# Convolution taps spread by TensorE and folded by VectorE, four value projections moved into the attention block, and three drives moved to GpSimd

**Trace summary.** One profiled execution on the slowest core, in us unless ns is written; L12 is line 12 of the kernel. 1 busy time (PEld: TensorE's weight loads), 2 busy tenths in 40 slices (PEclk: granted clock), 3 DMA queues, 4 the chain that ended last, 5 costly groups with the idle time before them and its releaser, 6 DMA issues. The chain is left out here.

```text
span 430.7 us, 5291 instructions; the slowest of 8 cores (426.8 to 430.7 us)
## 1 busy us (share of the span) xinstructions
PE 374.8 (87%) x1646; PEld 248.0 (58%) x1646; DVE 342.1 (79%) x375; ACT 273.7 (64%) x632; POOL 297.3 (69%) x192
## 2 busy tenths in 40 slices
PE   8737998998998998988998976996999989888696
PEld 3424565565565565545665664864666657556375
DVE  1179989999999999989999999944657665575914
ACT  3498499498598598579489586452664557325423
POOL 0289899999999999999999999652434344311300
PEclk9976999999999999999999998999999999999989
DMA  5577197299399694592373491006100000000000
GB/s 152 147 191 207 43 253 214 56 200 312 81 240 288 226 264 99 140 265 88 86 270 87 133 257 54 2 0 200 46 0 2 0 2 2 0 2 0 1 2 24
DMA packets 21923, 49.91 MB, mean 116 GB/s; under 512 B 3044, under 2 KB 11080, under 8 KB 21896
## 3 DMA queue, kind: packets, MB, share of 16 engines
q1 hardware_dynamic: 21896, 49.58, 41.9%
HBM read 48.98 MB, written 0.59 MB: 115 GB/s over the span
## 5 line engine op out<-in xcount | busy, mean ns | idle before, releaser
L295 POOL TENSOR_TENSOR hs<-hs,Cb 128x960 f32<-128x960 f32 (+1 forms) x96 | 181.2, 1929 | 11.9 <-DVE hs L584 9.6
L753 PE MATMUL psY<-hs,eye 128*128 128x320 f32 (+1 forms) x512 | 142.0, 427 | 1.6 <-POOL hs L295 1.6
L584 DVE TENSOR_TENSOR_SCAN hs<-dA,psB 128x960 f32<-128x960 f32 (+1 forms) x72 | 130.3, 1836 | 0.6 <-ACT dA L434 0.6
L753 PEld LDWEIGHTS psY<-hs,eye 128*128 128x128 f32 x512 | 97.9, 193 | 40.9 <-POOL hs L295 4.8
L434 ACT ACTIVATE dA<-dt,A 128x319 f32<-128x319 f32 x184 | 86.3, 546 | 0.0
L564 DVE TENSOR_TENSOR psB<-Bb,psV 128x960 f32<-128x960 f32 (+1 forms) x70 | 67.6, 994 | 0.1
L959 POOL TENSOR_TENSOR pr<-pr,rinv 128x512 f32<-128x512 f32 x32 | 33.4, 1044 | 47.6 <-DVE rinv L1428 47.5
L283 POOL TENSOR_TENSOR dB<-Bb,dtu 128x960 f32<-128x960 f32 x24 | 53.8, 2242 | 0.0
L584 DVE TENSOR_TENSOR_SCAN hs<-psB,dB 128x960 f32<-128x960 f32 x24 | 51.5, 2148 | 2.1 <-issue 1.7
L1294 ACT ACTIVATE pr<-at_S,nmax 128x256 f32<-128x256 f32 x64 | 29.7, 473 | 19.4 <-DVE nmax L1422 19.4
L701 PE MATMUL psP<-xn,big 128*128 128x320 f32 x128 | 36.3, 436 | 6.4 <-issue 4.3
(11 more groups left out here) (188 smaller groups left out, 528.2 us busy)
## 6 DMA issues: line engine op xcount, KB each, us to landing
Bb<-bc_rows SPq DMA_DIRECT2D x38, 480.0 KB, 7.2
Cb<-bc_rows SPq DMA_DIRECT2D x30, 480.0 KB, 12.5
Cb<-bc_rows SPq DMA_DIRECT2D x10, 384.0 KB, 9.2
big<-in_cw SPq DMA_DIRECT2D x4, 512.0 KB, 8.5
Bb<-bc_rows SPq DMA_DIRECT2D x7, 160.0 KB, 8.9
wq<-in_wq SPq DMA_DIRECT2D x2, 512.0 KB, 10.2
wo<-in_wo SPq DMA_DIRECT2D x2, 512.0 KB, 12.3
Cb<-bc_rows SPq DMA_DIRECT2D x6, 160.0 KB, 13.4
```

What stands on the lines that cost most here:

```text
L295: nc.gpsimd.tensor_tensor(hs[:, r, 0:n, t0:], hs[:, r, 0:n, t0:], Cb[:, U % 2, n0:n0 + n, t0:], ALU.mult).then_inc(z_done, 1)
L584: nc.vector.tensor_tensor_scan(hs[:, (U * NP + i) % HRING, 0:n].rearrange("p n t -> p (n t)"), decays, drive, 0.0, ALU.mult, ALU.add).then ...
L753: last = nc.tensor.matmul(psY[:, t0:T], eye[:], hs[:, (U * NP + i) % HRING, m, t0:], start=False, stop=(n0 + m == NS - 1))
```

**Starting point.**

| | before |
|---|---|
| median of 3 runs (lowest to highest) | 431.76 us (430.96 to 432.01) |
| the profiled execution's own time | 432.51 us |
| its span on the slowest core (all cores) | 430.7 us (426.8 to 430.7) |
| busy on that core: TensorE matmuls | 374.8 us, 87% |
| VectorE | 342.1 us, 79% |
| GpSimd | 297.3 us, 69% |
| ScalarE | 273.7 us, 64% |
| VectorE busy, 60 to 100 and 100 to 150 us | 39.68 of 40, 49.80 of 50 us |
| VectorE and GpSimd busy, 150 to 200 us | 47.33 and 50.00 of 50 us |
| TensorE and VectorE busy, 270 to 280 us | 10.00 and 10.00 of 10 us |
| TensorE and VectorE busy, 280 to 290 us | 9.98 and 4.85 of 10 us |
| TensorE busy, 290 to 300 and 320 to 360 us | 6.34 of 10, 38.31 of 40 us |

**Computes.**

```python
xz = jnp.einsum('bsd,ed->bse', x, ip_w)            # input projection; x is the rmsnorm of h
xi, z = jnp.split(xz, 2, axis=-1)
conv = jax.lax.conv_general_dilated(xt, cw[:, None, :], (1,), [(DC_ - 1, 0)], feature_group_count=DI_) + cb[:, None]
xi = silu(conv)                                    # 4 taps, 256 channels
dt, Bm, Cm = jnp.split(jnp.einsum('bse,fe->bsf', xi, xp_w), ...)
dt = softplus(dt @ dtp_w.T + dtp_b)
dA = jnp.exp(dt[..., None] * A)                    # "decay"
dBu = dt[..., None] * Bm[:, :, None, :] * xi[..., None]   # "drive"
h = dA * h + dBu ; y = sum over the 16 states of h * C    # a scan over 320 positions
y = (y + xi * Dp) * silu(z) ; h = h + y @ op_w.T
```

**Modification.**

1. The taps come as one row of 4 KB for each layer, on one partition. TensorE spreads a row over 128 partitions by a product with a row of ones into the PSUM tile psB, and VectorE folds all four layers from there, before its work of the first step. Of the warming products of TensorE at the start (`keep_warm`), four fall away. The gate halves of the projection weights of layers 1 to 3 are loaded later than the others.
2. The four units of the value projection of the first sequence go from TensorE's and ScalarE's last scan step to the first heads of the attention block.
3. GpSimd makes the drive of piece 3 in the last two steps and of piece 8 in the last one, and the orders on GpSimd, ScalarE and TensorE are fitted to that.

```diff
...
 SELECTED = (0, 1, 5)
-DVE_PIECES = tuple(i for i in range(NP) if i not in POOL_PIECES)
-NPOOL, NDVE = len(POOL_PIECES), len(DVE_PIECES)
+LAST_POOL_PIECES = {STEPS - 2: (2, 3, 4, 10), STEPS - 1: (2, 3, 4, 8, 10)}
+BY_POOL = [U * NP + i for U in range(STEPS) for i in LAST_POOL_PIECES.get(U, POOL_PIECES)]
+BY_DVE = [n for n in range(STEPS * NP) if n not in BY_POOL]
...
         yg = sb("yg", [P, NH, T])
+        rows = [hs[32 * (l % 2):32 * (l % 2) + 1, 5 - l // 2 * 2:7 - l // 2 * 2].rearrange("p r n t -> p (r n t)")[:, 0:DC * DI]
+                for l in range(L)]
         w1, w2, pre = hs[0:CD, HRING - 1, 0, 0:P], hs[:, HRING - 1, 1, 0:P], hs[:, HRING - 1, 2, 0:B * SC]
...
                 sp.dma_start(dst, src).then_inc(small_in, 16)
+            for l in range(L):
+                sp.dma_start(rows[l], dram["cw"](l)).then_inc(taps_in, 16)
             sp.dma_start(ip[:, 0, 0:DI], dram["ip"][0][:, 0:DI]).then_inc(front_in[0], 16)
-            sp.dma_start(cw[:, 0], dram["cw"](0)).then_inc(front_in[0], 16)
             sp.dma_start(ip[:, 0, DI:], dram["ip"][0][:, DI:]).then_inc(z_in, 16)
-
-            def front_weights(l):
-                for dst, src in ((ip[:, l], dram["ip"][l]), (cw[:, l], dram["cw"](l))):
-                    sp.dma_start(dst, src).then_inc(front_in[l], 16)
...
             sp.dma_start(H[:, 1, SC:T], dram["xT"][:, 1]).then_inc(x_in[1], 16)
-            front_weights(1)
-            front_weights(2)
+            for l in range(1, L):
+                sp.dma_start(ip[:, l, 0:DI], dram["ip"][l][:, 0:DI]).then_inc(front_in[l], 16)
             for f in range(STEPS):
                 spread(f)
+                if f == 0:
+                    for l in range(1, L):
+                        sp.dma_start(ip[:, l, DI:], dram["ip"][l][:, DI:]).then_inc(gates_in, 16)
                 if f + 1 < L:
-                    if f + 1 > 2:
-                        front_weights(f + 1)
                     proj_weights(f + 1)
...
-            def fold(l):
-
-                pool.wait_ge(front_in[l], 16 * 2)
-                nc.gpsimd.tensor_tensor(cw[:, l], ip[:, l, 0:DI].unsqueeze(1).broadcast_to([P, DC, DI]), cw[:, l],
-                                        ALU.mult).then_inc(folded, 1)
-
             def skip_weights(l):
...
-            pool.wait_ge(folded, 1)
-            fold(1)
-            for h in range(NH):
-                times_u(0, h)
-            fold(2)
             pool.wait_ge(small_in, 16 * 2)
...
             skip_weights(1)
+            for h in range(NH):
+                times_u(0, h)
             for U in range(STEPS):
...
                 drive(U, 2)
+                if by_pool(U, 3):
+                    drive(U, 3)
                 if U > 0:
                     times_u(U, 1)
-                times_c(U, 0)
+                if not by_pool(U, 3):
+                    times_c(U, 0)
                 if U == 0:
...
                 drive(U, 4)
+                if by_pool(U, 3):
+                    times_c(U, 0)
                 for i in range(2 if U == 0 else 1, 7):
                     times_c(U, i)
+                if by_pool(U, 8):
+                    drive(U, 8)
                 if U % B == 0 and 2 <= U // B + 1 < L:
-                    if U // B + 1 > 2:
-                        fold(U // B + 1)
                     skip_weights(U // B + 1)
...
                 act.wait_ge(proj_evac, U * NU + U_DT + h + 1)
-                if i in POOL_PIECES:
+                if by_pool(U, i):
...
                                          scale=QSCALE).then_inc(heads_evac, 1)
-                elif n < 8:
+                else:
                     nc.scalar.activation(k0[:, 2 * n - 8:2 * n - 6, :].rearrange("p a s -> p (a s)"), src,
-                                         ACT.Copy).then_inc(heads_evac, 1)
-                else:
-                    nc.scalar.activation(v0[:, (n - 8) // 2, n % 2 * BANK:(n % 2 + 1) * BANK], src,
                                          ACT.Copy).then_inc(heads_evac, 1)
...
                 f = U + 1
-                for i in (3, 5, 6, 2, 7, 8):
+                for i in (5, 6, 2, 3, 7, 8) if by_pool(U, 3) else (3, 5, 6, 2, 7, 8):
                     decay(U, i)
...
                 decay(f, 1)
-            for i in (3, 5, 6, 2, 7):
+            for i in (5, 6, 2, 3, 7):
                 decay(STEPS - 1, i)
...
             residual(STEPS - 2)
-            decay(STEPS - 1, 8)
             fin_deviation(0)
...
             fin_out()
+            decay(STEPS - 1, 8)
             for n in range(4):
...
             decay(STEPS - 1, 10)
-            for n in range(4, NQKV):
+            for n in range(4, NQK):
                 heads_out(n)
...
+            def fold(l):
+
+                dve.wait_ge(taps_spread, l + 1)
+                dve.wait_ge(front_in[l], 16)
+                nc.vector.tensor_tensor(cw[:, l], ip[:, l, 0:DI].unsqueeze(1).broadcast_to([P, DC, DI]),
+                                        psB[l % 2][:].rearrange("p (k e) -> p k e", e=DI), ALU.mult).then_inc(folded, 1)
+
             def gate(U, h):
...
             dve.wait_ge(small_in, 16 * 2)
-            dve.wait_ge(front_in[0], 16 * 2)
-            nc.vector.tensor_tensor(cw[:, 0], ip[:, 0, 0:DI].unsqueeze(1).broadcast_to([P, DC, DI]), cw[:, 0],
-                                    ALU.mult).then_inc(folded, 1)
+            fold(0)
             dve.wait_ge(consts_set, 1)
             normalise(0)
+            for l in range(1, L):
+                fold(l)
             spread_out(0)
...
                     gate(U - 1, 1)
-                if U > 0:
+                if U > 0 and not by_pool(U, 3):
                     drive(U, 3)
...
                     gate(U, 0)
-                drive(U, 8)
+                if not by_pool(U, 8):
+                    drive(U, 8)
                 drive(U, 9)
...
                 for _ in range(n):
-                    nc.tensor.matmul(psB[1][:, 0:BANK], data[:, 0:P], data[:, 0:BANK], start=True, stop=True)
+                    nc.tensor.matmul(psY[:], data[:, 0:P], data[:, 0:BANK], start=True, stop=True)
+
+            def spread_taps(l):
+
+                if l >= 2:
+                    pe.wait_ge(folded, l - 1)
+                lo = 32 * (l % 2)
+                for b in range(2):
+                    last = nc.tensor.matmul(psB[l % 2][:, b * BANK:(b + 1) * BANK], ones[lo:lo + 1, :],
+                                            rows[l][:, b * BANK:(b + 1) * BANK], start=True, stop=True)
+                last.then_inc(taps_spread, 1)
...
             nc.tensor.matmul(psP[1][:, 0:B * SC], w2, pre, start=True, stop=True).then_inc(pre_mm, 1)
-            keep_warm(2)
+            pe.wait_ge(small_in, 16 * 2)
+            pe.wait_ge(taps_in, 16 * L)
+            spread_taps(0)
             pe.wait_ge(pre_act, 2)
...
             pe.wait_ge(zero_set, 1)
-            pe.wait_ge(small_in, 16 * 2)
...
                     pe.wait_ge(z_in, 16)
+                elif f == B:
+                    pe.wait_ge(gates_in, 16 * (L - 1))
                 nc.tensor.matmul(bank[:, t0:T], ip[:, f // B, DI + h * P:DI + (h + 1) * P], xn[:, DC - 1 + t0:],
...
                     pe.wait_ge(heads_evac, n - 1)
-                if n < 8:
-                    w = (wq, wk)[n // 4]
-                    for i in range(2):
-                        c = (n % 4 * 2 + i) * P
-                        last = nc.tensor.matmul(psP[n % 2][:, i * S:(i + 1) * S], w[:, c:c + P], XN[:, fb],
-                                                start=True, stop=True)
-                else:
-                    t, half = (n - 8) // 2, n % 2
-                    last = nc.tensor.matmul(psP[n % 2][:], XN[:, fb, t * P:(t + 1) * P],
-                                            wv[:, half * BANK:(half + 1) * BANK], start=True, stop=True)
+                w = (wq, wk)[n // 4]
+                for i in range(2):
+                    c = (n % 4 * 2 + i) * P
+                    last = nc.tensor.matmul(psP[n % 2][:, i * S:(i + 1) * S], w[:, c:c + P], XN[:, fb],
+                                            start=True, stop=True)
                 last.then_inc(heads_done, 1)
...
             rms(0)
-            keep_warm(2)
+            spread_taps(1)
             in_x(0, 0)
             in_x(0, 1)
+            spread_taps(2)
             x_proj(0)
...
             in_z(0, 1)
+            spread_taps(3)
             dt_proj(0, 0)
...
             pe.wait_ge(eye_in, 16)
+            pe.wait_ge(folded, L)
             for g in SELECTED:
...
                     rms(f)
-                    reduce(U, 0)
+                    if not by_pool(U, 3):
+                        reduce(U, 0)
                     in_x(f, 0)
                     in_x(f, 1)
+                    if by_pool(U, 3):
+                        reduce(U, 0)
                     reduce(U, 1)
...
                         reduce(U, NG + g)
-                        project(2 * g + 3)
-                        project(2 * g + 4)
-            project(NQKV - 1)
```

(63 more changed lines are left out.)

**Forecast.** It took VectorE to bound the scan part, TensorE the last step and nearly the attention block. Terms +1.0 − 3.4 − 2.5 − 3.8 + 2.5 = −6.2 us gave 426.0 us, range 422.5 to 429.5.

**Effect.** The edit cost 2.0% of the run time.

The changed kernel is slower. Two of its four timed executions, at 455.34 and 456.13 us, had one of the chip's two dies slowed and are left out, and all comparisons here use undisturbed executions only. The other two took 440.35 and 440.53 us, and the ratio to the kernel before is 1.0195 (95% interval 1.0146 to 1.0244), about +8.5 us.

What follows compares the result with a forecast made beforehand.

Steps and rivals of the forecast that it cites:

- start: rows instead of broadcast, three more spreads: Kernel start: taps there about 1 us earlier, 2 us charged for three more TensorE spreads; net 1 us lost.
- GpSimd's folds gone: Scan part: 2.4 us come back from layer 3's fold, about 1 us more from the early ones.
- three drives to GpSimd: Last two scan steps: three drives leave VectorE, 3.3 us, counted as 2.5 us gained.
- four value units to the attention block: Scan part's end gains 3.8 us; in the attention block two units fit idle time, two cost 2.5 us.
- The rival that was named: Start and last scans: low-clock spreads (5.6 us or more), value units return whole, GpSimd's drives late; about 434 us; slower 0.05.

**Why the prediction was wrong.**

The prediction was 426.0 us, faster; measured were 440.4 us, slower by 1.95% (1.46 to 2.44). **The main cause is the start of the kernel: the first scan begins at 34.58 us instead of 25.38 us, +9.2 us, and 6.6 us of this come from TensorE's running much of it at the lower of its two clock levels (1.2 instead of 2.4 GHz). It fell to that level, or stayed at it, while busy with products that use one row of its array.** With the same products spread over all 128 rows, and nothing else changed but the zeroing that this needs, the first scan began 6.6 us earlier and the kernel took 433.5 instead of 440.4 us. The second cause is the move of piece 3's drives (one in each of the last two steps) to GpSimd, with the orders that came with it: with the three moved drives back on VectorE it took 435.3 us, and with both repairs 427.8 us, 0.95% (0.61 to 1.29) less than before the change.

Term by term:

| term | predicted | measured | from |
|---|---|---|---|
| start: rows instead of broadcast, three more spreads | +1.0 | +9.2 | first scan 25.38 to 34.58 us, mean of cores; 6.6 of it the clock |
| GpSimd's folds gone | −3.4 | −3.65 | intervals 33.40 to 31.83, 33.67 to 31.79, and 0.2 |
| three drives to GpSimd | −2.5 | +5 to +6 | mean spans 436.6 and 431.5 us, drives moved or not; with repaired spreads 430.4 and 424.2 |
| four value units to the attention block | −3.8 + 2.5 | −3.6 + 0.3 | 29.86 to 26.26 us, 135.53 to 135.85 us |

- **The start: the failed step.** The prediction priced a spread at 1.88 us, like two warming products, charged 2 us for three more of them, and took a one-row product for as good as a full one. The first did take 1.95 to 2.3 us on the six cores where TensorE had risen at about 6 us; then, on every core, the next took 3.8 us and the sixteen first projection products 6.1 to 7.6 us instead of 4.6. On core 3 TensorE was busy 10.00 of 10 us from 10 to 20 us at a granted clock of 0.51; before the change it was 1.00 at 8.82 us busy. The Trainium skill, TensorE: Matmul & The Clock Gate, Part 1, says that the clock depends on "how busy the PE has been recently", with the levels 1.2 and 2.4 GHz. The two levels agree with these durations (3.8 and 1.9 us for the same four instructions). How busy the profile says TensorE is did not foretell the level here, by the numbers of core 3. That the change also took away full-array warming products was not priced at all. The other 2.6 us of the start are, as read from the traces, the work and order of spreads and folds: the early rows of taps did bring the first projection products forward, by 0.5 us with full-row spreads (the prediction had 1), but two spreads of 1.88 us and the last fold stand between the products of the first step. So the start cost 2.6 us, and not 1.0, even with the clock repaired.
- **The rival that was named was the right one in kind, too small in size.** The prediction's other side spoke of spreads at a lower clock for "5.6 us or more" and of 434 us. But 5.6 us is three spreads at the higher level's 1.88 us; at the lower level's 3.8 us they are over 11. It also missed that the slow clock stretches what follows in the start, not the spreads alone, and it looked for the cost of the drives at the last scans, not at the norm.
- **The folds: right.** GpSimd was full, its fold of 2.42 us came back as a wait of VectorE; all intervals from step 1 to step 6 are now 31.8 us, like those of the kernel before that held no fold.
- **The drives: wrong in sign.** The prediction counted VectorE's saved time and asked only whether GpSimd had gaps. But with the drive its decay also changes place: a VectorE piece's decays go to a ring in SBUF, made ahead; a GpSimd piece's decays go to the PSUM bank of an earlier scan and must wait for it. ScalarE works in order. With the drive back it made the decays of piece 3 ahead of a wait for a scan; now it waited first and made them after it, ahead of the square for the next norm. So ScalarE waited 2.23 us (0.60 with the drives back), TensorE 3.13 us for the square (1.09), VectorE 1.95 us for the norm (none). TensorE also no longer had the sum of piece 0 to do between the square and the projection products. Then these products took 7.58 us instead of 4.55, at a granted clock of 0.59 instead of 1.00, and in the last step the final norm came 3.1 us late. With the spreads over all rows and only the drive of piece 8 moved, the kernel took 0.9892 of the time before, with none moved 0.9905: the whole cost is piece 3's. How much of it is ScalarE's late decays, how much the later sum of piece 0 and how much the clock that fell behind the waits was not separated.
- **The values: right in sign, its cost too high.** The last step was bound by TensorE, and 3.8 us were counted, 3.6 came. In the attention block two of the units filled a time in which TensorE waited for the first softmax (2.92 us idle before, 1.01 after), and their evictions lay where ScalarE waited too (3.16 us idle before, 1.57 after): in all 0.3 us, not 2.5. That the other two units, a little later, cost so little was not looked into.

Both gains that the prediction saw were real, −7 us together; they were covered by 9.2 and 5 to 6 us that it had at +1.0 and −2.5.

**What to carry to other kernels.**

A product of TensorE with one row can cost more than its own time: here it took the usual time when the clock was up, but the clock did not stay up (or come up) with it. Where one stands in a stretch that the kernel waits for, give it all rows (a selector with zeros), which repaired it here; warming products beside it are another way to try, not tried here. Check the duration of equal products, not the busy share. Before work moves to a less loaded engine, ask what moves with it: which buffer its other operand is in, what it must wait for there, and what stands behind that wait on an engine that works in order. The same work for TensorE was nearly free here (0.3 us) where it waited for a softmax, and at full price (3.6 us) at the end of a stage that it limits.

**What the hardware showed that was not expected.**

- TensorE, almost without a gap in its work, fell from the higher to the lower level on six cores, and did not rise on the other two, when groups of four instructions with one row (1x512) were its main work; with 128 rows it stayed or rose: 1.88 against 3.78 us for the same columns. In that run all weights but one row and nearly all data were zeros, so it is rows that counted here, not the values in them.
- Rows fewer than 128 went with a fall elsewhere too: in the kernel before, TensorE on core 5 was busy 5.00 of 5 us from 20 to 25 us, nearly all of it with products of 9 and 32 rows, and its granted clock was 0.78 there. With full-row spreads the clock fell during the products with 32 rows on seven of the eight cores (0.58 to 0.92 during them). No run tested these with all rows.
- The clock column can miss a low stretch at the start: core 0 shows 1.00 there while the sixteen products took 7.22 us instead of 4.58. So durations of equal products are to be compared.
